# Routed attention groups of an eight-core fused layer: three-product split float32 against plain float32 projections and scores on 64-row tiles

## The chip, the cores and the metric

The kernel runs on the 8 NeuronCores of one Trainium2 chip. Each core computes one of 8 sequences (512 tokens, 256 channels) and shares nothing with the others. The metric is the device time of the slowest core in microseconds (us), the median over runs. Engines: PE = TensorE (PEld its weight loads), DVE = VectorE, ACT = ScalarE, POOL = GpSimd, SP = SyncE, which here only issues DMAs.

## The reference

A conditioned transformer block, a linear and local attention block, a quaternion rotation, and then the part that the change touches: a routed attention with 4 groups. Each group picks 256 query tokens and 128 key tokens by two learned logits, attends with 8 heads of 64 channels and one null key, and adds its output back to the tokens that it picked.

```
q_top, q_idx = jax.lax.top_k(q_logits, NQ)            # NQ = 256 of 512 tokens, per group
kv_top, kv_idx = jax.lax.top_k(kv_logits, NK)         # NK = 128
q = jnp.einsum('bgnd,ged->bgne', queries, w_q)        # d = 256, e = 8 heads * 64
kv = jnp.einsum('bgnd,ged->bgne', key_values, w_kv)
k = jnp.concatenate([nk, k], axis=-2)                 # one null key: 129 keys
attn = jax.nn.softmax(jnp.einsum('bghid,bghjd->bghij', q, k) * DH ** (-0.5), axis=-1)
o = jnp.einsum('bgne,gde->bgnd', o, w_out) * q_scores # then scatter-add and mean over the picks
```

All of it is float32.

## The kernel before, in words

There are two phases. `phase_dense` (up to 190 us of the profiled execution) does the first blocks. `phase_routed` does the rotation and the 4 groups. Every engine has a hand-written order of work, and semaphores tie them together; there is no scheduler.

TensorE takes a product either in plain float32 or in `float32r` (`F32R`), a shorter format. To keep precision with `F32R`, an operand is split: `hi` is the value rounded to `F32R`, `lo` the rest, and `three(hi_lo, other)` makes three products, hi*hi, hi*lo and lo*hi. `parts` adds up a list of products in one PSUM bank. Before, all the big products of a group go this way.

One group runs as follows (names and lines as in the listing).

- `one_hot` (L1358) makes the matrix `hot` that picks tokens: 4 token tiles, each with 256 query columns (L1365) and 128 key columns (L1367). DVE makes it for groups 0 and 1, POOL for 2 and 3.
- `gather` (PE, L1633) multiplies the rotated tokens, split as `x2_hi` and `x2_lo`, by `hot`: 4 products of 384 columns for each of 2 channel halves `d` and each part `c`. The parts have a bank each, and ACT copies them out as `xg_hi` and `xg_lo` (`gathered`); the second channel half waits for those copies.
- `query_proj`, `key_proj`, `value_proj` (PE, L1612 by way of `parts`): 24, 24 and 6 products with the split weights `w_hi`, `w_lo`. ACT makes `w_hi` (`high_weights`, L1431) and POOL `w_lo` (`low_weights`, L1395) from weights that SP loads in three pieces a group into two buffers.
- `queries`, `high_keys`, `null_keys` on ACT and `low_queries`, `low_keys` on DVE bring queries and keys from PSUM to SBUF as hi and lo. `kT_hi` and `kT_lo` hold two heads side by side on 128 rows, with zeros where the other head's rows are, so that one product of 258 columns gives the scores of two heads; POOL writes those zeros at the start of the phase (L1399).
- `scores(n, u)` (PE): call `u` of 4 gives 4 heads of one query tile, as 2 banks x 3 products. `maxima` (DVE, L1926) and `exps` (ACT, L1483) follow; POOL multiplies by the reciprocal sums (L1406).
- `to_keys` (transposes, L1698), `weigh` (L1726, values in plain float32 on two 64-column halves of the array), `output` (L1739, with `wo_hi` and `wo_lo`, split by ACT at L1467 and POOL at L1411) and `scatter` (L1751).

PE interleaves these: while group n is in its scores, group n+1 is gathered and projected. At the start of the phase PE also has `logit_row` (transposes, L1583), `rotate` (plain float32, L1765), `earlier_sums` (small bf16 products, L1591 and L1595) and `null_values` (L1605) in between.

```
            logit_row(3)
            for d in range(ND):
                for c in range(2):
                    gather(0, d, c)
                if d == 0:
                    null_values(1)
            earlier_sums(2)
            query_proj(0)
            earlier_sums(3)
            key_proj(0)
```

Of the kernel before, what the change touches and what calls it, by code (L numbers as in the profile page):

```python
# [6 lines left out]
F32 = mybir.dt.float32  # L7
# [6 lines left out]
P = 128  # L14
# [57 lines left out]
def phase_dense(nc, t, dr):  # L72

    with ExitStack() as ctx:
# [117 lines left out]
        def part(n):  # L193
# [27 lines left out]
            "lg_ps", "null_high")}  # L221
# [61 lines left out]
        def _(pool):  # L283
# [40 lines left out]
            pool.wait_ge(s["wall_loaded"], 16)  # L324
            pool.wait_ge(s["null_high"], 1)
            pool.tensor_tensor(t["nk_lo"][:, :, :], t["wall"][:, :, WC["nk"][0]:WC["nk"][1]],
                               t["nk_hi"][:, :, :].bitcast(F32), ALU.subtract).then_inc(t["null_low"], 1)
# [15 lines left out]
        def _(act):  # L343
# [128 lines left out]
            for m in range(NM):  # L472
                gate_tanh(m)
                if m:
                    gated_high(m - 1)
                if m == 2:
                    act.wait_ge(s["wall_loaded"], 16)
                    act.activation(t["nk_hi"][:, :, :], t["wall"][:, :, WC["nk"][0]:WC["nk"][1]], ACT.Copy)\
                        .then_inc(s["null_high"], 1)
# [775 lines left out]
def phase_routed(nc, t, dr):  # L1255

    with ExitStack() as ctx:
# [23 lines left out]
        w_raw = (t["raw_first"], sb("raw_second", [P, WS_N]))  # L1281
        w_hi = sb("w_hi", [P, 2, WS_N], F32R)
        w_lo = sb("w_lo", [P, 2, WS_N], F32R)
# [3 lines left out]
        kT_hi = sb("kT_hi", [P, NE, 2, S1], F32R)  # L1287
        kT_lo = sb("kT_lo", [P, NE, 2, S1], F32R)
        hot = sb("hot", [P, NT, W2], F32R)
        xg_hi = sb("xg_hi", [P, ND, W2], F32R)  # L1290
        xg_lo = sb("xg_lo", [P, ND, W2], F32R)
        score = sb("score", [P, 2, 4])
        qT_hi = sb("qT_hi", [P, NE, NQ], F32R)
        qT_lo = sb("qT_lo", [P, NE, NQ], F32R)
# [6 lines left out]
        wo_hi = sb("wo_hi", [P, NE, D], F32R)  # L1301
        wo_lo = sb("wo_lo", [P, NE, D], F32R)
# [26 lines left out]
        def ws(part, g, name):  # L1329
            a, b = WS[name]  # L1330
            return part[:, g % 2, a:b].rearrange("p (k n) -> p k n", k=ND)

        def piece(c):
            return slice(c * ND * E, (c + 1) * ND * E)

        last_wo_hi, last_wo_lo = (part[:, G % 2, 0:NE * D].rearrange("p (k n) -> p k n", k=NE) for part in (w_hi, w_lo))

        s = {n: ctx.enter_context(nc.semaphore("c_" + n)) for n in (
            "raw10", "raw11", "raw12", "x2_ps", "w_hi", "w_lo", "x2_hi", "x2_lo", "zeros",
            "gates_act", "gates_dve", "qT_high", "kT_high", "row_ps", "compared", "link", "sums_ps", "place",  # L1340
# [843 lines left out]
```

## Time and profile before

| | |
|---|---|
| median of 3 runs | 316.15 us (315.59 to 317.46) |
| profiled execution, span of its slowest core (2) | 316.7 us |
| spans of its 8 cores | 308.9 to 316.7 us |
| busy, core 2: PE, DVE, ACT, POOL | 294.5, 193.3, 171.8, 117.0 us |
| routed phase, core 2 | from 190.2 us to the end |

The page gives no other time for the profiled execution than its spans. A busy PE in it is not a PE at its peak, since products are pipelined and their ends are modelled; how fast PE goes is read from the distance between starts, or from the chain that ended last. The granted clock is the share of TensorE's full 2.4 GHz that it was given; 0.5 is its lower level, 1.2 GHz.

### The profile page before, as it was taken

The numbers are of one execution on the slowest core, as the hardware profiler recorded it, in microseconds if no ns is written. First come the engines' busy times: TensorE is split into PE (matmuls) and PEld (weight loads), VectorE is DVE, ScalarE is ACT, GpSimd is POOL, SyncE is SP. The second block draws the span as 40 slices with busy tenths as digits, with TensorE's granted clock in tenths as the row PEclk, the third lists the DMA queues.
The fourth block names the chain that finished last, engine by engine and source line by source line (L and its number), as shares of the span: only waits on it lengthen the run. The fifth ranks groups of instructions, "written<-read, shape, count | busy, mean of one in ns | idle before, by whom it ended". The sixth has DMA issues, their size and how long they took to land. (4 is left out here: it accounts for less than half of the span.)

```text
span 316.7 us, 5168 instructions; the slowest of 8 cores (308.9 to 316.7 us)
## 1 busy us (share of the span) xinstructions
PE 294.5 (93%) x1897; PEld 229.2 (72%) x1897; DVE 193.3 (61%) x458; ACT 171.8 (54%) x430; POOL 117.0 (37%) x79
## 2 busy tenths in 40 slices
PE   7499969998999999998999999698999999999995
PEld 5246745544546788887978877497897998898874
DVE  4727968777493664454697018928589448547553
ACT  2546766777881432223756215256984496584920
POOL 5435739200000160000264009144269659847200
PEclk9789998999999999999999999699999999999999
DMA  7973030000000660000000007414000000000001
GB/s 158 350 177 107 35 133 2 1 3 0 3 0 1 230 245 2 0 0 3 0 0 2 2 0 263 137 36 143 22 3 0 3 0 2 0 3 0 0 2 66
DMA packets 5576, 16.91 MB, mean 53 GB/s; under 512 B 544, under 2 KB 2336, under 8 KB 5168
## 3 DMA queue, kind: packets, MB, share of 16 engines
q1 hardware_dynamic: 5120, 13.45, 13.4%
q0 software_dynamic: 432, 3.15, 3.0%
q8 instruction: 15, 0.25, 0.3%
q14 instruction: 9, 0.07, 0.1%
HBM read 16.04 MB, written 0.52 MB: 52 GB/s over the span
## 5 line engine op out<-in xcount | busy, mean ns | idle before, releaser
L973 DVE TENSOR_REDUCE mtok<-ps 128x1 f32<-128x512 f32 x64 | 40.7, 685 | 11.4 <-PE ps L582 10.6
L390 ACT ACTIVATE p_t<-ps 128x512 f32<-128x512 f32 x64 | 34.2, 603 | 14.0 <-PE ps L608 13.7
L608 PE MATMUL ps<-stack_q,stack_k 128*128 128x512 f32 x64 | 25.6, 443 | 2.8 <-DMA stack_q<-mrow 2.6
L1483 ACT ACTIVATE p<-ps,fneg 128x129 f32<-128x129 f32 x64 | 22.6, 376 | 7.2 <-DVE fneg L1926 7.1
L582 PE MATMUL ps<-stack_k,stack_q 128*128 128x512 f32 x64 | 25.2, 428 | 0.6 <-DVE mtok L973 0.3
L1406 POOL TENSOR_TENSOR p<-p,frec 128x1032 f32<-128x1032 f32 x7 | 13.4, 1911 | 26.6 <-DVE frec L1934 26.6
L608 PEld LDWEIGHTS ps<-stack_q,stack_k 128*128 128x128 f32 x64 | 12.2, 197 | 14.8 <-ACT p_t L390 9.9
L1395 POOL TENSOR_TENSOR w_lo<-raw_second,w_hi 128x1024 fp32r<-128x1024 f32 x6 | 14.4, 2414 | 13.0 <-ACT w_hi L1431 13.0
L1612 PE MATMUL ps<-xg_hi,w_hi 128*128 128x256 f32 (+1 forms) x64 | 18.3, 286 | 0.1
L1876 DVE SCALAR_TENSOR_TENSOR not_after<-ps,logits,mask_b 128x512 bf16<-128x512 f32 (+3 forms) x32 | 15.5, 542 | 4.8 <-PE ps L1583 4.8
L1612 PE MATMUL ps<-xg_hi,w_lo 128*128 128x256 f32 (+1 forms) x64 | 17.7, 277 | 0.0
L1612 PE MATMUL ps<-xg_lo,w_hi 128*128 128x256 f32 (+1 forms) x64 | 17.7, 277 | 0.0
L622 PE MATMUL ps<-p_t,va 128*32 128x512 f32 x128 | 17.0, 604 | 0.4 <-ACT p_t L390 0.3
L582 PEld LDWEIGHTS ps<-stack_k,stack_q 128*128 128x128 f32 x64 | 12.5, 197 | 4.8 <-ACT stack_k L366 1.7
L406 ACT ACTIVATE tg<-ps 128x512 f32<-128x512 f32 x8 | 4.8, 597 | 20.5 <-PE ps L679 20.5
L1926 DVE TENSOR_REDUCE fneg<-ps 128x4 f32<-128x516 f32 x16 | 10.7, 688 | 8.2 <-PE ps L1612 8.1
L330 POOL TENSOR_TENSOR k_e<-k_pos,k_e 128x768 f32<-128x768 f32 x1 | 1.8, 1836 | 36.6 <-ACT k_e L497 36.6
L1395 POOL TENSOR_TENSOR w_lo<-raw_first,w_hi 128x1024 fp32r<-128x1024 f32 x6 | 14.1, 2381 | 0.0
L1483 ACT ACTIVATION_READ_ACCUMULATOR p<-ps,fneg 128x1 f32 x64 | 13.7, 214 | 0.0
L1060 DVE SCALAR_TENSOR_TENSOR gT<-tg,ps 128x512 f32<-128x512 f32 x8 | 5.5, 688 | 13.0 <-ACT tg L406 13.0
L293 POOL TENSOR_TENSOR small<-small 128x4 f32<-128x4 f32 x2 | 2.0, 1022 | 30.6 <-DVE small L1132 30.6
L1612 PEld LDWEIGHTS ps<-xg_hi,w_hi 128*128 128x128 f32 x64 | 12.1, 190 | 0.4 <-ACT xg_lo L1454 0.2
(312 smaller groups left out, 888.0 us busy)
## 6 DMA issues: line engine op xcount, KB each, us to landing
mlp_raw<-in_wm POOLq DMA_DIRECT2D x3, 1024.0 KB, 5.7
raw_first<-in_ws SPq DMA_DIRECT2D x6, 512.0 KB, 4.5
raw_second<-in_ws SPq DMA_DIRECT2D x6, 512.0 KB, 3.8
wall<-in_wc SPq DMA_DIRECT2D x1, 2120.0 KB, 12.5
wa<-in_wa SPq DMA_DIRECT2D x2, 512.0 KB, 7.9
wb_raw<-in_wb SPq DMA_DIRECT2D x1, 896.0 KB, 8.7
x<-in_x SPq DMA_DIRECT2D x1, 512.0 KB, 5.9
out<-x SPq DMA_DIRECT2D x4, 128.0 KB, 1.8
```

Source lines behind the costliest of these rows:

```text
L390: act.activation(p_t[:, step % 2, j, :], bank(later_bank(u)), ACT.Exp, scale=0.25)\
L582: pe.matmul(bank(u % 3), stack_q[:, h, c * P:(c + 1) * P], stack_k[:, h // 2, :], start=True, stop=True).then_inc(s["s_ps"], 1)
L608: pe.matmul(bank(later_bank(u)), stack_k[:, h // 2, kt * P:(kt + 1) * P], stack_q[:, h, :], start=True, stop=True).then_inc(s["st_ps"], 1)
L622: last = pe.matmul(bank(6)[STRIP * j:STRIP * (j + 1), :], va[:, kt, 4 * g + j, :], p_t[:, step % 2, j, :], start=(kt == 0), stop=(kt == NT ...
L973: dve.tensor_reduce(mtok[:, c, column:column + 1], bank(u % 3), AX, ALU.max).then_inc(s["smax"], 1)
L1060: dve.scalar_tensor_tensor(gT[:, m % 2, :], tg[:, m % 2, :], 1.0, bank(2 + m % 2), ALU.add, ALU.mult).then_inc(s["tg2_ready"], 1)
L1395: pool.tensor_tensor(w_lo[:, g % 2, piece(c)], w_raw[g % 2][:, piece(c)], w_hi[:, g % 2, piece(c)].bitcast(F32), ALU.subtract).then_inc(s[ ...
L1406: pool.tensor_tensor(p[:, c, :, :], p[:, c, :, :], frec[:, FH * c:FH * c + FH, None].to_broadcast([P, FH, S1]), ALU.mult).then_inc(s["p_re ...
L1483: act.activation(p[:, u // 2, h, :], bank(2 * (u % 2) + a // 2)[:, (a % 2) * S1:(a % 2 + 1) * S1], ACT.Exp, bias=fneg[:, c:c + 1], accum_o ...
L1612: last = pe.matmul(out, a, b, start=(k == 0), stop=(k == len(pairs) - 1))
L1876: dve.scalar_tensor_tensor(not_after[:, m % AHEAD, j, j * P:], bank(ROW_BANKS[m])[:, j * P:], logits[:, j, r:r + 1], mask_b[:, 0:L - j * P ...
L1926: dve.tensor_reduce(fneg[:, 4 * u:4 * u + 4].rearrange("p (a c) -> p a c", a=2), bank(2 * (u % 2), 2).rearrange("p (a n) -> p a n", a=2)[: ...
```

## The change

The gather is added up hi and lo into one bank for each channel half, so that PSUM holds the float32 tokens; ACT copies them out once, as float32 `xg`. Query, key and value projections multiply `xg` by the raw float32 weights, one plain product where there were three. Queries and keys stay float32 (`qT`, `kT`, no zeros, one copy each). Scores become plain float32 products on 64 rows, one for each head: the two heads of a 128-row block use row halves 0 to 63 and 64 to 127 and write to two banks. `w_hi`, `w_lo`, `low_queries`, `low_keys`, the split null keys and the zeros go away. Weights have a buffer for each group, and SP loads each group's in one DMA without waiting. Only `wo` is still split, by POOL alone, for all groups in buffers of their own: groups 0 and 1 at the start of the phase, 2 and 3 after POOL's one-hots. `exps` and `maxima` read the new places of the heads.

```diff
         def _(sp):
-            def raw(g):
-                for c in range(3):
-                    if g >= 2:
-                        sp.wait_ge(s["w_lo"], 3 * (g - 2) + c + 1)
-                    sp.dma_start(w_raw[g % 2][:, piece(c)], dr["ws"][g][:, piece(c)]).then_inc(s[f"raw{g % 2}{c}"], 16)
             for g in range(1, G):
-                raw(g)
+                sp.dma_start(w_raw[g][:, :], dr["ws"][g]).then_inc(s[f"raw{g}"], 16)
...
         def _(pool):
-            for part in (kT_hi, kT_lo):
-                pool.memset(part[:, :, :, :].bitcast(F32), 0.0).then_inc(s["zeros"], 1)
-            low_weights(0)
-            low_weights(1)
+            def output_weights(g):
+                pool.tensor_copy(wo_hi[:, g, :, :], wg(g, "wo", NE)).then_inc(s["wo_hi"], 1)
+                pool.wait_ge(s["wo_hi"], g + 1)
+                pool.tensor_tensor(wo_lo[:, g, :, :], wg(g, "wo", NE), wo_hi[:, g, :, :].bitcast(F32), ALU.subtract)\
+                    .then_inc(s["wo_lo"], 1)
+            pool.wait_ge(s["wall_loaded"], 16)
+            for g in range(2):
+                output_weights(g)
...
                 if n + 2 < G:
                     one_hot(pool, n + 2)
-                    low_weights(n + 2)
+                    output_weights(n + 2)
...
         def _(act):
             def gathered(n, d):
-                for c, part in enumerate((xg_hi, xg_lo)):
-                    act.wait_ge(s["xg_ps"], n * 4 + 2 * d + c + 1)
...
-                    act.activation(part[:, d, :], bank(5 - c)[:, 0:W2], ACT.Copy).then_inc(s["xg_ready"], 1)
+                act.wait_ge(s["xg_ps"], n * 2 + d + 1)
...
+                act.activation(xg[:, d, :], bank(5 - d)[:, 0:W2], ACT.Copy).then_inc(s["xg_ready"], 1)
...
-            high_weights(0)
             for c in range(2):
                 act.wait_ge(s["x2_ps"], c + 1)
...
                     null_keys(n + 1)
-                    output_weights(n)
-                    if n + 2 < G:
-                        high_weights(n + 2, [0])
-                    high_keys(n + 1)
-                    if n + 2 < G:
-                        high_weights(n + 2, [1, 2])
+                    keys(n + 1)
...
             def query_proj(n):
-                pe.wait_ge(s["xg_ready"], n * 4 + 4)
-                pe.wait_ge(s["w_lo"], 3 * n + 1)
+                pe.wait_ge(s["xg_ready"], n * 2 + 2)
+                pe.wait_ge(s[f"raw{n}" if n else "raw00"], 16)
...
-                                     [x for d in range(ND) for x in three(
-                                         (ws(w_hi, n, "wq")[:, d, e], ws(w_lo, n, "wq")[:, d, e]),
-                                         (xg_hi[:, d, 0:NQ], xg_lo[:, d, 0:NQ]))])
+                                     [(ws(n, "wq")[:, d, e], xg[:, d, 0:NQ]) for d in range(ND)])
...
             def scores(n, u):
...
                 for b in range(2):
                     e = 2 * (u % 2) + b
-                    q = [part[:, e, (u // 2) * P:(u // 2 + 1) * P] for part in (qT_hi, qT_lo)]
-                    k = [part[:, e, :, :].rearrange("p a n -> p (a n)") for part in (kT_hi, kT_lo)]
-                    last = parts(bank(2 * (u % 2) + b)[:, 0:2 * S1], three(q, k))
+                    for hh in range(2):
+                        rows = slice(64 * hh, 64 * hh + 64)
+                        last = pe.matmul(bank(2 * (u % 2) + hh)[:, b * S1:(b + 1) * S1],
+                                         qT[rows, e, (u // 2) * P:(u // 2 + 1) * P], kT[rows, e, :],
+                                         start=True, stop=True)
```

The order of instructions shows the change at two places. The first is POOL at the start of the routed phase, up to its first multiplication of probabilities. Before:

```order
L1399 MEMSET kT_hi 128x1032
L1399 MEMSET kT_lo 128x1032
L1395 TENSOR_TENSOR w_lo<-raw_first,w_hi 128x1024 x3
L1395 TENSOR_TENSOR w_lo<-raw_second,w_hi 128x1024 x3
L1406 TENSOR_TENSOR p<-p,frec 128x1032 x2
```

And in the changed kernel:

```order
L1367 CAST wo_hi<-wall 128x1024
L1369 TENSOR_TENSOR wo_lo<-wall,wo_hi 128x1024
L1367 CAST wo_hi<-wall 128x1024
L1369 TENSOR_TENSOR wo_lo<-wall,wo_hi 128x1024
L1379 TENSOR_TENSOR p<-p,frec 128x1032 x2
```

Two clears and six subtractions, which waited for ACT's `w_hi`, became two copies with a subtraction each, which wait for a load alone.

The second is PE in group 0, from the second half of the next group's gather to the beginning of the next group's query projection. Before (the six L1612 rows are the scores, `kT` and `qT` in three products for each of two banks):

```order
L1633 MATMUL ps<-hot,x_lo 128x384 x4
L1612 MATMUL ps<-kT_hi,qT_hi 128x258
L1612 MATMUL ps<-kT_lo,qT_hi 128x258
L1612 MATMUL ps<-kT_hi,qT_lo 128x258
L1612 MATMUL ps<-kT_hi,qT_hi 128x258
L1612 MATMUL ps<-kT_lo,qT_hi 128x258
L1612 MATMUL ps<-kT_hi,qT_lo 128x258
L1612 MATMUL ps<-xg_hi,w_hi 128x256
```

And in the changed kernel, from the first half of the gather on:

```order
L1618 MATMUL ps<-kT,qT 128x129 x4
L1565 MATMUL ps<-hot,x_hi 128x384 x4
L1565 MATMUL ps<-hot,x_lo 128x384 x4
L1618 MATMUL ps<-kT,qT 128x129 x4
L1546 MATMUL ps<-xg,raw 128x256 x8
```

Nothing changed its place on PE; six products of 258 columns became four of 129 on half the rows, and the 24 of the query projection became 8.

## Rows read from the trace of the kernel before

**Rows 1.** The head of the page: the profiled execution's span.
```profile
span 316.7 us, 5168 instructions; the slowest of 8 cores (308.9 to 316.7 us)
```

**Rows 2.** Stretches: length, busy of PE, PEld, DVE, ACT, POOL, granted clock, DMA, GB/s.
```profile
190.00:200.50 10.50, 7.41 (x70) 5.61 (x70) 8.95 (x27) 4.86 (x10) 8.85 (x5) 0.97 0.75 255
200.50:207.00 6.50, 6.48 (x31) 4.59 (x32) 5.12 (x20) 1.38 (x4) 0.00 (x0) 0.53 0.24 76
...
241.40:291.60 50.20, 50.08 (x388) 45.42 (x389) 30.00 (x61) 32.06 (x105) 37.05 (x24) 1.00 0.01 1
291.60:316.70 25.10, 20.87 (x150) 17.49 (x150) 12.99 (x25) 10.73 (x42) 1.91 (x1) 0.98 0.07 22
```

**Rows 3.** PE in order of time; in brackets its idle time before, and who ended it.
```profile
200.52 1.65 PE L1633 MATMUL ps<-hot,x_hi 128*128 128x384 f32 x4 [2.92 <-DVE hot L1367]
...
220.87 0.94 PE L1633 MATMUL ps<-hot,x_hi 128*128 128x384 f32 x4 [1.20 <-DVE hot L1367]
...
222.92 0.39 PE L1612 MATMUL ps<-kT_hi,qT_hi 128*128 128x258 f32 x1 [0.42 <-ACT p L1483]
223.15 0.28 PE L1612 MATMUL ps<-kT_lo,qT_hi 128*128 128x258 f32 x1
223.27 0.28 PE L1612 MATMUL ps<-kT_hi,qT_lo 128*128 128x258 f32 x1
```

**Rows 4.** DVE in order of time: one-hots of groups 0 and 1, and `x_lo`.
```profile
195.64 1.17 DVE L1365 TENSOR_SCALAR hot<-cr,place 128x256 fp32r<-128x256 f32 x1
196.73 2.36 DVE L1367 TENSOR_SCALAR hot<-cr,place 128x128 fp32r<-128x128 f32 x1
...
199.28 0.28 DVE L1367 TENSOR_SCALAR hot<-cr,place 128x128 fp32r<-128x128 f32 x1
...
200.39 1.28 DVE L1991 TENSOR_TENSOR x_lo<-ps,x_hi 128x512 fp32r<-128x512 f32 x2
...
216.92 2.43 DVE L1367 TENSOR_SCALAR hot<-cr,place 128x128 fp32r<-128x128 f32 x1
```

**Rows 5.** POOL in order of time: subtractions of the weights, and a copy of `wo`.
```profile
191.97 7.03 POOL L1395 TENSOR_TENSOR w_lo<-raw_first,w_hi 128x1024 fp32r<-128x1024 f32 x3
...
216.75 2.51 POOL L1395 TENSOR_TENSOR w_lo<-raw_second,w_hi 128x1024 fp32r<-128x1024 f32 x1 [1.55 <-ACT w_hi L1431]
...
287.29 1.04 POOL L1416 CAST w_hi<-wall 128x1024 fp32r<-128x1024 f32 x1
288.42 2.37 POOL L1418 TENSOR_TENSOR w_lo<-wall,w_hi 128x1024 fp32r<-128x1024 f32 x1
```

**Rows 6.** The chain that ended last: start, us, what; plain float32 counts two instructions a product.
```profile
191.25 1.73 PE ps L1765 x8
...
200.52 2.93 PE ps L1633 x8
...
208.08 3.09 PE ps L1612 x24
...
211.61 2.75 PE ps L1612 x24
...
223.92 1.39 PE ps L1633 x8
...
236.63 1.50 PE ps L1612 x6
238.13 0.44 PE ps L1705 x4
238.56 1.88 PE ps L1726 x16
...
241.37 1.65 PE ps L1612 x12
```

**Rows 7.** PE in order of time: context sums of the dense phase, and what follows.
```profile
160.02 1.64 PE L756 MATMUL ps<-vb,k_e 64*96 64x102 f32 x28
161.59 0.66 PE L744 MATMUL ps<-co,lp 128*128 128x128 f32 x4
```

More of the change, by code:

```diff
@@ L1279, in phase_routed @@
         sg = sb("sg", [P, NT, 2, G, 2], F32R)
-        w_raw = (t["raw_first"], sb("raw_second", [P, WS_N]))
-        w_hi = sb("w_hi", [P, 2, WS_N], F32R)
-        w_lo = sb("w_lo", [P, 2, WS_N], F32R)
+        w_raw = (t["raw_first"], *(sb(f"raw_{g}", [P, WS_N]) for g in range(1, G)))
         nvw = sb("nvw", [FH, G, D])
@@ L1327, in wg, with ws @@
             return wall[:, g, a:b].rearrange("p (k n) -> p k n", k=k)
-        def ws(part, g, name):
+        def ws(g, name):
             a, b = WS[name]
[L1331 to L1336, printed above, removed]
+            return w_raw[g][:, a:b].rearrange("p (k n) -> p k n", k=ND)
         s = {n: ctx.enter_context(nc.semaphore("c_" + n)) for n in (
-            "raw10", "raw11", "raw12", "x2_ps", "w_hi", "w_lo", "x2_hi", "x2_lo", "zeros",
-            "gates_act", "gates_dve", "qT_high", "kT_high", "row_ps", "compared", "link", "sums_ps", "place",
+            "raw1", "raw2", "raw3", "x2_ps", "x2_hi", "x2_lo", "null_keys",
+            "gates_act", "gates_dve", "row_ps", "compared", "link", "sums_ps", "place",
             "place_ps", "nvw_ps", "nvw_ready",
@@ L1420, in _ @@
                 if n + 2 < G:
                     one_hot(pool, n + 2)
-                    low_weights(n + 2)
+                    output_weights(n + 2)
         @block.scalar
         def _(act):
-            def high_weights(g, pieces=range(3)):
-                for c in pieces:
-                    act.wait_ge(s[f"raw{g % 2}{c}"], 16 * (g // 2 + 1))
-                    need(act, "v_ps", g - 1)
-                    act.activation(w_hi[:, g % 2, piece(c)], w_raw[g % 2][:, piece(c)], ACT.Copy)\
-                        .then_inc(s["w_hi"], 1)
@@ L1650, in key_proj @@
                 pe.wait_ge(s["qT_ready"], n * 2 + 1)
-                pe.wait_ge(s["w_lo"], 3 * n + 2)
+                pe.wait_ge(s[f"raw{n}" if n else "raw01"], 16)
                 for e in range(NE):
@@ L1654, in key_proj @@
                     last = parts(bank(4)[:, e * NK:(e + 1) * NK],
-                                 [x for d in range(ND) for x in three(
-                                     (ws(w_hi, n, "wk")[:, d, es], ws(w_lo, n, "wk")[:, d, es]),
-                                     (xg_hi[:, d, NQ:W2], xg_lo[:, d, NQ:W2]))])
+                                 [(ws(n, "wk")[:, d, es], xg[:, d, NQ:W2]) for d in range(ND)])
                 last.then_inc(s["k_ps"], 1)
@@ L1668, in value_proj @@
             def value_proj(n):
-                pe.wait_ge(s["kT_ready"], n * 2 + 2)
-                pe.wait_ge(s["w_lo"], 3 * n + 3)
-                parts(bank(4), [x for d in range(ND) for x in three(
-                    (xg_hi[:, d, NQ:W2], xg_lo[:, d, NQ:W2]),
-                    (ws(w_hi, n, "wv")[:, d, :], ws(w_lo, n, "wv")[:, d, :]))]).then_inc(s["v_ps"], 1)
+                pe.wait_ge(s["kT_ready"], n + 1)
+                pe.wait_ge(s[f"raw{n}" if n else "raw02"], 16)
+                parts(bank(4), [(xg[:, d, NQ:W2], ws(n, "wv")[:, d, :]) for d in range(ND)]).then_inc(s["v_ps"], 1)
             def scores(n, u):
```

124 lines of the change are left out of this document (34 added, 90 removed).

## The prediction

> **What bounds the kernel now.** I read the page's head, then TensorE (PE) by stretches, then its idle times in order of time, then the two engines that end those idle times, and last the chain that ended last for durations. The profiled execution is core 2's, with a span of 316.7 us [rows 1]; that is 0.55 us above the median of the runs, 316.15 us, so what I subtract from the one I subtract from the other. A measurement of this kernel can tell about 0.5% (1.6 us) from no change.
>
> The routed phase begins at 190 us. By stretches [rows 2], from 241.4 to 291.6 us PE is busy for 50.08 of 50.20 us, while VectorE (DVE) has 30.0, ScalarE (ACT) 32.1 and GpSimd (POOL) 37.1. So there only PE's own work counts: what the change takes from the other three is worth nothing in that stretch, and what it takes from or gives to PE is worth all of itself. PE waits in two other places. It sits idle for 2.92 us ahead of the first gather, and in group 0 for 1.20 and 0.42 us [rows 3]. The first two of these waits end with a DVE `hot` instruction. DVE's rows show why it is late [rows 4]: one `hot` half, which otherwise takes 0.28 us, took 2.36 us and ended at 199.09, and in group 0 another took 2.43 us and ended at 219.35. POOL's rows [rows 5] show the `w_lo` subtractions ending at those same moments: three from 191.97 to 199.00, one from 216.75 to 219.26. DVE's one-hots stand still while POOL subtracts. After the first wait comes a stretch at a granted clock of 0.53, 200.5 to 207 us [rows 2]: mostly the lower level, 1.2 GHz, after 2.92 us of idle PE.
>
 For 512 columns I take twice the 256-column pass, 0.43 us, as an estimate.
> - Query: 24 products (3.09 us, that is 24 x 0.12 [rows 3] and 0.21 of start-up) become 8, so 16 passes x 0.216 = 3.46, and the start-up: 3.67. Cost **+0.58**.
> - Key: 24 products of 128 columns (2.75 us) become 16 passes x 0.11 = 1.76, and 0.07 of start-up: 1.83. Gain **-0.92**.
> - Value: 6 products (1.50 us) become 4 passes x 0.43 = 1.72, and 0.11: 1.83. Cost **+0.33**.
>
> Together -0.01 us a group, so **0.0**: float32 projections buy PE nothing. The splitting that they spare ACT, DVE and POOL is hidden under PE in groups 1 and 2.
>
> **Scores.** Each call (4 a group) now has 4 products of 129 columns on 64 rows: 8 passes. If the two row halves run side by side, that is 4 pairs x 0.11 = 0.44 us. The nearest row says that they do: the dense phase's context sums are float32 on 64 rows, alternate between the halves and between banks, and 28 passes of 102 columns start within 161.59 - 160.02 = 1.57 us, 0.056 us each, where 102/256 x 0.216 = 0.086 us is what one alone would take [rows 7]. Changing the shape of the array costs something, though. The weighted values, 16 passes of 256 columns in two column halves, took 1.88 us, 0.15 over 8 x 0.216 [rows 6]; coming back is not told apart by a row, and I take half as much again, an estimate: 0.22 us for in and out. The Trainium skill ("TensorEngine Tiling (Array Packing)", Key Properties) states that changing the tiling mode drains TensorE. A full drain would be a product's latency less its pitch, 0.28 - 0.12 = 0.16 us each way [rows 3], 0.32 in and out; that would make the whole sum some 1.1 us smaller than with the measured 0.22. The row decides.
>
> A group has three visits (calls 0 and 1 stand together): 16 pairs x 0.11 + 3 x 0.22 = 2.42 us. Before, 12 products took 1.65 us [rows 6], so a group of 24 took 3.30. Gain 0.88 in each of groups 0 to 2. In the last group PE is busy for only 20.9 of the last 25.1 us [rows 2], and its later scores wait for exponentials, so I count 0.1. Sum **-2.7 us**. Bounds: -4.9 with free shape changes (three groups x 1.54, and 0.3), and +3.5 where the halves take turns (a group is 32 x 0.11 + 0.66 = 4.18 us, 0.88 more than now, four times).
>
> **The start of the phase.** POOL no longer clears `kT` and waits for `w_hi`; it now copies and subtracts `wo` for groups 0 and 1 at once. Such a copy took 1.04 us and such a subtraction 2.37 us [rows 5]: from 190.16, two of each and 0.1 for their link end near 197.1. DVE's first `hot` starts at 195.64 [rows 4], so it is still held, to 197.1 in place of 199.0; its other halves follow at their own pace. Gain 1.9, of which I count **-1.5 us**, because `x_lo` (1.28 us for two) stands behind the one-hots on DVE and becomes what the gather's second half waits for. Bounds: 0, if POOL's four instructions are stretched by DVE, and -3.0, the whole wait.
>
> ACT's three `w_hi` copies ahead of `x_hi`, the null-key split in the dense phase and SP's pieces cost and give nothing here: `x_hi` waits for the rotation, which PE does no earlier. SP now issues three loads of 1.5 MB without waits. At the 255 GB/s of that stretch [rows 2] all 4.7 MB are in after 18.5 us, at 209, and the first third at 196; group 1's query, which wants it, stands behind group 0's key projection, now at 211.6 us [rows 6]. Only the stores stand behind them in SP's queue.
>
> **Group 0.** POOL is idle while DVE writes the one-hots of group 1 (no `w_lo` is left there), so the 1.20 us of wait goes entirely. The 0.42 us before scores(0, 2) waits for the first exponentials; these start earlier by the shorter scores, and I count 0.3 of it. **-1.5 us**; bounds 0 and -1.62.
>
> **Clock.** In the slow stretch half a gather took 2.93 us where group 0's later half took 1.39 [rows 6]. At 0.53 for 6.5 us [rows 2], at most 6.5 x 0.47 = 3.0 us come back if the half clock does not happen, and 0 if it does. The wait ahead of it shrinks from 2.9 to about 1.4 us, near the 1.20 us wait of group 0, behind which half a gather took those 1.39 us. That speaks for a gain, though the work just before (transposes, one-column sums) stays as it is. Part of a gain would meet the `x_lo` wait. I take **-1.0 us**.
>
> **Sum.** 0.0 - 2.7 - 1.5 - 1.5 - 1.0 = -6.7 us: 316.7 becomes 310.0, and 316.15 becomes **309.5 us**. The second half of `xg`, `qT` and `kT` on ACT and DVE goes too (the two-step hand-over ahead of query, key and value projections). Where PE had other work in its queue it is worth nothing; the cover is the transposes and rank sums that already stand between the steps. Were that cover gone, each hand-over would show about 1 us.
>
> **Rivals.**
> - *The halves take turns.* Two products on different rows might not overlap with 128 stationary columns (the row that shows overlap has 96). Then scores lose 3.5 rather than gain 2.7: 309.5 + 6.2 = 315.7 us, no change. Against it stands [rows 7]. Chance 0.06.
> - *Another engine becomes the bound.* With less on PE, the exponentials and the reductions ahead of them might set each group's pace, and the 2.7 us of scores would turn into waits on ACT: 309.5 + 2.7 = 312.2 us. Against it: 32.1 us of ACT in 50.2 [rows 2]; for it, the 0.42 us wait on ACT that is there already. Chance 0.14.
> - *Slower: unhidden weight loads on the row tiles.* Place: the scores line. If on 64-row tiles each pass also waited for its own weights, a pass would cost 0.22 us (a load the length of a 128-column pass, then the pass), and nothing would overlap: 32 x 0.22 + 0.66 = 7.7 us a group against 3.30, +17.6 over four groups in place of -2.7: 309.5 + 20.3 = 329.8 us. It decides the sign once a pass costs more than about 0.115 us with no overlap: 128 passes and 2.6 us of shape changes then use up the 13.2 us of now and the other gains, 4.0 us. Chance 0.05.
> - *The change does little where it counts.* The first wait and the half clock stay (POOL still holds DVE) and only scores and group 0 gain: 316.15 - 4.2 = 312.0 us. Chance 0.15, and faster all the same.
>
> **How the numbers follow.** The forecast's own case, 309.5 within about 2.5 us, has 0.60. The range is **305.3 to 313.0**. Its low end adds free shape changes (2.2) and the rest of the clock (2.0) to the forecast's gains; its high end takes in the second and the fourth rival, with 0.8 for runs that differ. Outside lie the first and the third, 0.11, and some of the tails. Faster by over 0.5% (below 314.6): 0.60 + 0.14 + 0.15 = 0.89, less 0.01 for a tail: **0.88**. Within 0.5%: **0.07**. Slower: **0.05**.
>
> **What would show it.** Right: float32 query 3.5 to 3.8 us, key 1.8, value 1.8; scores starting in pairs a few ns apart, 0.6 to 0.7 us for a lone call; the `hot` wait of group 0 gone; the wait ahead of the first gather 1 to 1.5 us, with the `hot` that is held ending at POOL's second `wo_lo`; PE still busy without gaps in groups 1 and 2. Wrong: score passes 0.11 us apart one by one; PE waiting for ACT's exponentials in groups 1 and 2; a half clock as long as now or in new places; `raw` landing late.

## The result, and the profile after

The changed kernel takes **313.36 us** (median of 20 runs) against 316.61 us for the kernel before, run beside it: ratio **0.9872**, 95% interval 0.9845 to 0.9899. So it is faster by 1.3%. The ratio compares executions in the chip's faster state alone, while the medians are over all 20 (five of the changed kernel's were in a slower state), so it is not their quotient. Carried over to the 316.15 us of the first runs this is 312.1 us (311.2 to 313.0), inside the range but near its upper end; the median itself, 313.36, lies 0.36 above it, and 3.9 above the forecast of 309.5.

The head of the changed kernel's page, from an execution of 313.29 us:

```profile
span 311.4 us, 5000 instructions; the slowest of 8 cores (305.8 to 311.4 us)
PE 293.7 (94%) x1857; PEld 221.7 (71%) x1857; DVE 175.9 (56%) x442; ACT 148.3 (48%) x390; POOL 89.6 (29%) x67
```

Time less span is 1.9 us here, and 1.8 to 1.9 in the profiled executions of all ten experiments. The execution of before with a span of 316.7 [rows 1] therefore took some 318.6 us (an estimate), 2 us above that kernel's median.

Which core is the slowest is mostly decided ahead of the routed phase. That phase begins between 184.4 and 190.2 us on the cores of the kernel before and between 184.7 and 190.3 us in the changed one, and core 2 begins last in both (up to there its granted clock was 0.97 and 0.96 in the mean; on core 0 of the kernel before, which begins at 184.5, it was 1.00). So what the change does on a core that begins early can stay hidden in the time, and the stages below say more than the spans.

PE is as busy as before (293.7 us, before 294.5), although DVE, ACT and POOL each lost 17 to 27 us. So most of the work that was taken off those three stood beside work of PE. The next table places the gain. Each stage runs from the first product of one step to the first of the next (a group ends with the end of its `weigh`); the numbers come from the starts in each trace, and groups 0 to 2 agree within 0.05 us on all 8 cores of a run.

| stage, us | before | changed | forecast of the difference |
|---|---|---|---|
| phase start to first gather, no half clock in it | 10.3 | 8.6 | -1.5 |
| the same, half clock in it | 10.5 (3 cores) | 9.4 (5 cores) | |
| gather to query projection, no half clock | 5.3 | 5.0 to 5.3 (all 8) | |
| the same, half clock in it | 6.1 to 7.6 (5 cores) | none | -1.0 |
| query to first scores | 10.00 | 10.14 | 0.0 |
| group 0 | 22.37 | 20.60 | -1.5 - 0.9 |
| groups 1 and 2 | 51.11 | 50.81 | -1.8 |
| last group, no half clock | 25.2 | 25.1 | -0.1 |
| the same, half clock in it | none | 26.7, 28.2 (2 cores) | |

In core 2 the span fell by 5.3 us: 3.3 at the start (-0.90 to the gather, -2.56 after it, +0.15 to the scores), 1.77 in group 0, and only 0.4 in everything behind; the phase itself began 0.13 us later.

**The start.** POOL in order of time in the changed kernel, then DVE (columns as in [rows 4, 5]):

```profile
190.31 1.04 POOL L1367 CAST wo_hi<-wall 128x1024 fp32r<-128x1024 f32 x1 [17.98 <-POOLq L75]
191.42 2.35 POOL L1369 TENSOR_TENSOR wo_lo<-wall,wo_hi 128x1024 fp32r<-128x1024 f32 x1
193.72 1.04 POOL L1367 CAST wo_hi<-wall 128x1024 fp32r<-128x1024 f32 x1
194.84 2.36 POOL L1369 TENSOR_TENSOR wo_lo<-wall,wo_hi 128x1024 fp32r<-128x1024 f32 x1
```
```profile
197.45 0.35 DVE L1346 TENSOR_SCALAR hot<-cr,place 128x256 fp32r<-128x256 f32 x1
...
199.29 1.28 DVE L1907 TENSOR_TENSOR x_lo<-ps,x_hi 128x512 fp32r<-128x512 f32 x2
200.49 0.17 DVE L1910 TENSOR_SCALAR sigmoids<-sigmoids 128x32 f32<-128x32 f32 x1
```

The second `wo_lo` ends at 197.20 us (forecast 197.1). In core 2 the one-hots start after POOL is done, and none is held for 2.4 us as in [rows 4]. PE on two cores, core 2 first, which has a half clock ahead of the gather, then core 3, which has none there:

```profile
199.76 0.94 PE L1565 MATMUL ps<-hot,x_hi 128*128 128x384 f32 x4 [0.34 <-ACT x_hi L1440]
```
```profile
193.79 0.97 PE L1565 MATMUL ps<-hot,x_hi 128*128 128x384 f32 x4 [1.22 <-DVE hot L1348]
194.99 0.97 PE L1565 MATMUL ps<-hot,x_lo 128*128 128x384 f32 x4 [0.22 <-DVE x_lo L1907]
```

The wait of 2.92 us [rows 3] became 0.34 or 1.22 us. Where it is 1.22, a `hot` still ends it, and `x_lo` then ends the next, as forecast; where it is 0.34, the rotation itself was slower (at the lower clock level) and `x_hi` comes last. In group 0 the wait of 1.20 us ahead of the gather is gone, and the next one, 0.42 us before, is still there (core 2):

```profile
217.95 0.72 PE L1618 MATMUL ps<-kT,qT 64*128 64x129 f32 x8 [0.30 <-ACT p L1426]
```

**PE's steps.** The chain that ended last in core 2 of the changed kernel (columns as in [rows 6]; L1546 projections, L1565 gather, L1618 scores, L1669 `output`):

```profile
192.00 2.80 PE ps L1695 x8
...
199.76 1.84 PE ps L1565 x8
...
213.25 1.72 PE ps L1546 x4
...
236.44 1.09 PE ps L1618 x16
237.53 1.62 PE ps L1669 x12
...
242.37 0.65 PE ps L1618 x8
243.01 1.58 PE ps L1565 x8
...
246.50 1.41 PE ps L1565 x8
247.91 0.65 PE ps L1618 x8
248.56 3.65 PE ps L1546 x16
...
253.09 1.79 PE ps L1546 x16
...
257.38 1.82 PE ps L1546 x4
```

Query 3.65, key 1.79, value 1.82 us: forecast 3.67, 1.83, 1.83. Half a gather behind the start's wait takes 1.84 us, not 2.93. Sixteen score passes take 1.09 us and eight take 0.65, so eight more cost 0.44: 0.055 us each, at the pace of [rows 7]. The two row halves do run side by side. But 0.65 is 0.21 over those 0.44, and the step *behind* a visit to the row tiles (a run of score products between other steps) is longer too: 1.58 us of gather against 1.41 behind `scatter`.

**A new wait.** POOL, then PE, in group 1 of core 2; group 2 shows the same 24.8 us later:

```profile
252.89 1.91 POOL L1379 TENSOR_TENSOR p<-p,frec 128x1032 f32<-128x1032 f32 x1 [4.09 <-DVE frec L1850]
```
```profile
254.95 0.38 PE L1642 MATMUL ps<-co,p 128*8 128x128 f32 x2
```

The key projection's last pass starts at 254.60 in the trace, so the null transposes could start a pass of 0.11 us later, at 254.71. They want POOL's probabilities, which are done at 254.80, and start at 254.95: 0.24 us of PE are lost, in group 1 and again in group 2.

**An old wait that went.** In group 1 the chain of the kernel before left PE for ACT and DVE: the value projection waited for `kT_lo`, the lo part of the split keys, and PE lost 0.24 us ahead of it (0.69 us from the start of the last routing products to its own, where group 2 has 0.45). The prediction had counted this two-step hand-over as hidden. In group 2 there is no such wait, and in the changed kernel in neither.

```profile
261.98 0.71 DVE kT_lo L1914
262.69 0.04 issue
262.73 1.66 PE ps L1612 x6
```

**A half clock in the last group.** There PE waits twice for exponentials (core 2 here, where the clock stayed up), and on cores 3 and 4 the clock fell at that place. A stretch of core 3 (columns as in [rows 2]) shows 0.52 granted:

```profile
289.87 0.72 PE L1618 MATMUL ps<-kT,qT 64*128 64x129 f32 x8 [0.22 <-ACT p L1426]
291.27 0.72 PE L1618 MATMUL ps<-kT,qT 64*128 64x129 f32 x8 [0.68 <-ACT p L1426]
```
```profile
286.50:293.60 7.10, 7.10 (x32) 6.22 (x32) 3.09 (x7) 3.81 (x17) 1.27 (x1) 0.52 0.00 1
```

Core 3's last group took 28.2 us and core 4's 26.7, where the others took 25.1 to 25.7. A core that the clock hits there can become the slowest one, as core 7 did in the experiment with two visits.

### The profile page after: what moved, and what is told of

Same layout as the page of the kernel before. It is cut to its first block and busy times, and to the rows that moved or that the text cites. A ratio compares the mean times of both kernels' runs of the same rounds, so it can differ in the third digit from the quotient of the medians.

```text
span 311.4 us, 5000 instructions; the slowest of 8 cores (305.8 to 311.4 us)
## 1 busy us (share of the span) xinstructions
PE 293.7 (94%) x1857; PEld 221.7 (71%) x1857; DVE 175.9 (56%) x442; ACT 148.3 (48%) x390; POOL 89.6 (29%) x67
## 5 line engine op out<-in xcount | busy, mean ns | idle before, releaser
L385 ACT ACTIVATE p_t<-ps 128x512 f32<-128x512 f32 x64 | 34.2, 602 | 15.3 <-PE ps L599 15.1
L573 PE MATMUL ps<-stack_k,stack_q 128*128 128x512 f32 x64 | 25.7, 434 | 0.6 <-DVE mtok L964 0.3
L1546 PE MATMUL ps<-xg,raw 128*128 128x256 f32 (+1 forms) x96 | 17.0, 330 | 0.0
L1546 PEld LDWEIGHTS ps<-xg,raw 128*128 128x128 f32 x96 | 14.5, 191 | 1.5
L1618 PEld LDWEIGHTS ps<-kT,qT 64*128 64x128 f32 x128 | 8.1, 187 | 4.9 <-issue 2.8
L1618 PE MATMUL ps<-kT,qT 64*128 64x129 f32 x128 | 10.4, 290 | 1.2 <-ACT p L1426 1.2
L359 ACT ACTIVATE stack_q<-ps 64x512 fp32r<-64x512 f32 x16 | 9.4, 589 | 3.4 <-PE ps L550 3.2
L417 ACT ACTIVATE lp<-ps,small 128x256 f32<-128x256 f32 x16 | 7.4, 472 | 5.6 <-DVE small L1067 5.5
```

Source lines behind the costliest of these rows:

```text
L385: act.activation(p_t[:, step % 2, j, :], bank(later_bank(u)), ACT.Exp, scale=0.25)\
L573: pe.matmul(bank(u % 3), stack_q[:, h, c * P:(c + 1) * P], stack_k[:, h // 2, :], start=True, stop=True).then_inc(s["s_ps"], 1)
L1546: last = pe.matmul(out, a, b, start=(k == 0), stop=(k == len(pairs) - 1))
L1618: last = pe.matmul(bank(2 * (u % 2) + hh)[:, b * S1:(b + 1) * S1], qT[rows, e, (u // 2) * P:(u // 2 + 1) * P], kT[rows, e, :], start=True, ...
```

## The experiments

My theory after the result: PE's steps barely changed in sum, and the gain came from POOL letting go of DVE. Rivals: the shorter scores or the float32 projections carry it. The stages of all kernels, with ratios to the kernel before in the same runs:

| kernel | median | ratio, 95% interval | group 0 | groups 1+2 | routed phase, 8 cores |
|---|---|---|---|---|---|
| before | 316.0 to 317.4 | 1 | 22.37 | 51.11 | 124.5 to 126.5 |
| changed | 313.36 | 0.9872 (0.9845 to 0.9899) | 20.60 | 50.81 | 120.6 to 123.7 |
| scores only | 314.50 | 0.9927 (0.9890 to 0.9964) | 21.61 | 50.16 | 122.1 to 125.3 |
| projections only | 312.81 | 0.9865 (0.9810 to 0.9920) | 21.33 | 51.31 | 121.4 to 122.2 |
| scores on 128 rows | 314.03 | 0.9917 (0.9880 to 0.9955) | 21.16 | 52.36 | 122.9 to 124.0 |
| two visits | 313.76 | 0.9859 (0.9785 to 0.9933) | 20.14 | 50.81 | 120.4 to 123.3 |
| before, POOL held off | 312.38 | 0.9885 (0.9836 to 0.9935) | 20.73 | 51.11 | 119.7 to 121.5 |
| changed, `wo` later | 311.77 | 0.9848 (0.9793 to 0.9902) | 20.60 | 50.81 | 119.4 to 121.8 |
| changed, kept busy | 311.62 | 0.9869 (0.9824 to 0.9913) | 20.60 | 50.81 | 120.6 to 121.8 |
| combined | 310.10 | 0.9797 (0.9741 to 0.9852) | 20.09 | 49.75 | 117.9 to 119.8 |
| combined, busy at the start | 311.06 | 0.9800 (0.9738 to 0.9862) | 20.09 | 49.75 | 117.8 to 120.0 |
| before, POOL held off, busy at the start | 311.05 | 0.9825 (0.9768 to 0.9882) | 20.73 | 51.11 | 119.7 to 121.5 |

The expectations read groups 1 and 2 from group 1's first score call, 0.9 us later than the table, which begins with the end of group 0's `weigh`. Counted their way: before 50.2, changed 49.9, scores only 49.3, projections only 50.6, scores on 128 rows 51.6, two visits 50.0 us.

**Scores only.** The kernel before with only the score part of the change; projections, `w_lo` on POOL and all splitting of weights stay. With the split keys POOL's two clears at the start of the phase go too. In `scores`:

```diff
-                    last = parts(bank(2 * (u % 2) + b)[:, 0:2 * S1], three(q, k))
+                    for hh in range(2):
+                        rows = slice(64 * hh, 64 * hh + 64)
+                        last = pe.matmul(bank(2 * (u % 2) + hh)[:, b * S1:(b + 1) * S1],
+                                         qT[rows, e, (u // 2) * P:(u // 2 + 1) * P], kT[rows, e, :],
+                                         start=True, stop=True)
```

> The kernel before with only the scores changed: queries and keys plain float32 with one copy each, scores on 64-row tiles in two banks, null keys copied once; projections and the gather stay split. Read over groups 1 and 2 together (first score call of group 1 to the end of group 2's weighted values, PE never waiting): 50.2 us before, 49.9 in the changed kernel. Theory (each visit to the 64-row tiles costs some 0.4 us of PE, 0.2 in and 0.2 out, so the scores themselves give only 0.25 us a group): 49.7 us, and the whole about 1 us faster, since the wait of group 0 on POOL's subtractions stays. Rival (the scores give 0.85 us a group, as forecast, and the float32 projections eat it): 48.5 us, and about 2.7 us faster.

Groups 1 and 2 lost 0.56 and 0.39 us, not 0.88 each, and no wait for POOL's probabilities showed. The 49.3 us lie between theory (49.7) and rival (48.5); in group 1 the old wait ahead of the value projection went as well, so group 2's 0.39 is the cleaner price of the scores. The time fell by more than the theory said (0.9927, where 1 us would be 0.997), and not by the scores alone: without POOL's clears the hold ended 0.5 us earlier (9.8 us to the gather on the core without a half clock), and no core had a half clock behind the gather. Against this, five of eight cores had one in the last group (26.6 to 28.2 us).

**Projections only.** The changed kernel with the scores of before; POOL's clears of the padded keys wait for group 0's one-hots, so that they do not hold those:

```diff
-                    for hh in range(2):
...
+                    q = [part[:, e, (u // 2) * P:(u // 2 + 1) * P] for part in (qT_hi, qT_lo)]
+                    k = [part[:, e, :, :].rearrange("p a n -> p (a n)") for part in (kT_hi, kT_lo)]
+                    last = parts(bank(2 * (u % 2) + b)[:, 0:2 * S1], three(q, k))
```

> The changed kernel with the split scores of before (three products of 258 columns on zero-padded keys, hi and lo of queries and keys); gather, projections, weights and the output's split as changed. Groups 1 and 2 together: theory (projections are neutral on PE, query +0.55, key -0.84, value +0.31): 50.2 us. Rival (projections cost what the scores gave): 51.6 us. In both the wait of group 0 on POOL is gone; DVE and ACT have the two-step hand-over again. Whole: 2 to 4 us faster than before by the theory, no faster than 1.5 us by the rival.

The time is that of the changed kernel although the scores are the old ones. Groups 1 and 2 are 0.20 us *longer* than before, nearer the theory than the rival; the new wait for POOL is in each of them. The gain lies in the start (8.6 to 9.4 us to the gather, 5.0 to 5.3 behind it, on all cores, and 9.65 from the query to the first scores) and in group 0.

**Scores on 128 rows.** The changed kernel, scores in plain float32 on zero-padded keys, so that the array keeps its shape (POOL's clear waits for the one-hots here too):

```diff
-                        last = pe.matmul(bank(2 * (u % 2) + hh)[:, b * S1:(b + 1) * S1],
-                                         qT[rows, e, (u // 2) * P:(u // 2 + 1) * P], kT[rows, e, :],
-                                         start=True, stop=True)
+                    last = pe.matmul(bank(2 * (u % 2) + b)[:, 0:2 * S1], qT[:, e, (u // 2) * P:(u // 2 + 1) * P],
+                                     kT[:, e, :, :].rearrange("p a n -> p (a n)"), start=True, stop=True)
```

> The changed kernel with plain float32 scores on all 128 rows (two heads side by side in zero-padded keys, 2 products of 258 columns a call), so that the array never changes its shape for the scores. 4 passes of 0.217 are 0.87 us a call, against 0.44 side by side. Groups 1 and 2 together: theory (0.4 us for each of 3 visits a group): 49.9 + 2 x (1.72 - 1.2) = 50.9 us. Rival (0.22 us a visit as forecast): 49.9 + 2 x (1.72 - 0.66) = 52.0 us.

Groups 1 and 2 became 1.55 us longer. The chain of this kernel prices the way out of a visit (L1623 scores, L1572 gather, L1553 query):

```profile
243.52 0.98 PE ps L1623 x4
244.50 1.41 PE ps L1572 x8
...
249.22 0.87 PE ps L1623 x4
250.09 3.45 PE ps L1553 x16
...
262.86 1.94 PE ps L1623 x8
```

Behind scores that keep the shape the gather takes 1.41 us and the query 3.45; behind row tiles they took 1.58 and 3.65. So leaving the tiles costs 0.17 to 0.20 us, beside 0.21 for entering them: **0.4 us a visit**, against products at their undisturbed pace. The stage total says less. It came out half way between theory (50.9) and rival (52.0): 0.78 us a group were lost, where four full-row calls should cost 1.72 us more than four on row tiles, less three visits. That makes a visit worth 0.31 us. The difference lies in the full-row calls, some of which start late as well: 0.98 us in the chain above where the next call takes 0.87, and 1.94 for two adjacent calls at a pace of 1.74. So a visit costs 0.4 us in itself, and 0.3 beside the alternative.

**Two visits.** The changed kernel with calls 2 and 3 adjacent, behind the gather, in groups 0 to 2:

```diff
-                scores(n, 2)
                 if n:
                     gather(n + 1, 0, 0)
                     gather(n + 1, 0, 1)
                     scatter(n - 1)
                 gather(n + 1, 1, 0)
                 gather(n + 1, 1, 1)
+                scores(n, 2)
                 scores(n, 3)
```

> The changed kernel with score calls 2 and 3 of groups 0 to 2 next to each other, behind the next group's gather, so that a group visits the 64-row tiles twice and not three times. Groups 1 and 2 together: theory (0.4 us a visit): 49.1 us; rival (0.22): 49.45 us. If the later exponentials become a wait, PE shows idle time ahead of the transposes or the key projection and the gain is lost.

A visit less gave 0.46 us in group 0 and 0.28 in group 1, and group 2 became 0.28 longer, so that groups 1 and 2 together stayed where they were (0.45 to 0.8 us less was expected). There PE waited 0.67 us ahead of the first transposes for probabilities that stood behind DVE's four additions of the null token (1.68 us), a wait that the merged calls uncovered. The price of a visit is therefore read from groups 0 and 1 alone.

**Before, POOL held off.** The kernel before with two waits added, and nothing else:

```diff
                     need(pool, "v_ps", g - 1)
+                    if g == 0 and c == 1:
+                        pool.wait_ge(s["hot"], 8)
+                    if g == 1 and c == 2:
+                        pool.wait_ge(s["hot"], 16)
```

> The kernel before, with one edit: two of POOL's weight subtractions in group 0 and one in group 1 wait until DVE has written its one-hots; nothing else changes. Theory (POOL holds DVE's one-hots, and that alone makes the first gather and group 0's gather late): no one-hot over 0.5 us; the 1.20 us wait in group 0 goes, so group 0 falls from 22.37 to 21.0-21.3 us; the first gather waits under 1.5 us instead of 2.9 on undisturbed cores; groups 1 and 2 stay at 26.27 and 24.84 within 0.1. Time 1.5 to 3.5 us under the kernel before (313 to 315). Rival (POOL's delay only moves: the query projection then waits for the late subtractions): group 0 shrinks, but the stretch from the first gather to the first scores grows by 1 us or more, and the time stays at 316 to 317.

Two added waits gave 0.9885, which cannot be told from the whole change's 0.9872. Core 2 of this kernel, POOL, DVE and PE:

```profile
188.31 2.37 POOL L1399 TENSOR_TENSOR w_lo<-raw_first,w_hi 128x1024 fp32r<-128x1024 f32 x1
193.98 4.74 POOL L1399 TENSOR_TENSOR w_lo<-raw_first,w_hi 128x1024 fp32r<-128x1024 f32 x2 [3.30 <-DVE hot L1367]
```
```profile
191.97 0.35 DVE L1365 TENSOR_SCALAR hot<-cr,place 128x256 fp32r<-128x256 f32 x1
...
193.81 1.28 DVE L1995 TENSOR_TENSOR x_lo<-ps,x_hi 128x512 fp32r<-128x512 f32 x2
195.01 1.39 DVE L1998 TENSOR_SCALAR sigmoids<-sigmoids 128x32 f32<-128x32 f32 x1
```
```profile
194.28 0.94 PE L1637 MATMUL ps<-hot,x_hi 128*128 128x384 f32 x4 [0.34 <-ACT x_hi L1502]
```

No one-hot is held; the gather comes 7.75 us after the phase's start instead of 10.3 (9.4 on the two cores with a half clock there), no core has a half clock behind it, and group 0 lost 1.64 us, more than expected. The rival, late subtractions ahead of the query, did not come: from gather to scores it is 15.0 us, in the kernel before 15.3 without a half clock.

**Changed, `wo` later.** One line: POOL's `output_weights(0)` and `(1)` wait for group 0's one-hots.

```diff
             pool.wait_ge(s["wall_loaded"], 16)
+            pool.wait_ge(s["hot"], 8)
             for g in range(2):
```

> The changed kernel, with POOL's two copies and two subtractions of wo held until DVE has written group 0's one-hots. Theory (in the changed kernel POOL still holds the first one-hots, as forecast, and on the cores where the half clock falls ahead of the gather another wait, for x_hi, has taken its place): the stretch from the phase's start to the first gather falls from 8.63 to about 7.6 us on cores without a half clock there and stays at 9.4 within 0.2 on those with one; all later stages unchanged; time 0 to 1 us under the changed kernel (312.4 to 313.4). Rival (POOL's hold is no longer on the path anywhere): no stage changes by over 0.1 us.

The two cores without a half clock ahead of the gather reach it after 7.75 us instead of 8.63; the other six take 9.3 to 9.4. So the changed kernel still had 0.9 us of POOL's hold in it, on those cores where nothing else came later. Its time cannot be told from the changed kernel's (0.9848 and 0.9872). Beside the kernel before with POOL held off, this one tells what the new formats are worth when the hold is gone in both: without half clocks 119.4 against 119.75 us of routed phase, **0.4 us** (one profiled execution each).

**Changed, kept busy.** One product of 512 columns ahead of the third, two ahead of the fourth score call of the last group, read by nobody:

```diff
                     output(n - 1, [0])
+                    keep_warm(1, 4)
                     scores(n, 2)
+                    keep_warm(2, 4)
                     scores(n, 3)
```

> The changed kernel, with three added products whose result nobody reads (512 columns, float32r): one ahead of the third, two ahead of the fourth score call of the last group, where TensorE waits 0.39 and 0.85 us for exponentials. Theory (these two waits bring on the half clock in the last group, which takes back 1.6 or 3.1 us on the cores it hits): no core shows a half clock between the last group's start and 4 us before the end; the last group takes 25.0 to 25.4 us on all 8 cores, against 25.1 to 28.2 in the changed kernel; time 0.5 to 2 us under it (311.4 to 312.9). Rival (the half clock there comes from outside, whatever TensorE does): cores with 26.7 or 28.2 us remain, and the time is the changed kernel's plus 0 to 0.4 us.

All cores took 25.1 to 25.9 us in the last group. Core 3 over the same step (columns as above):

```profile
288.00:295.00 7.00, 6.77 (x56) 5.83 (x54) 4.52 (x9) 4.46 (x20) 1.71 (x1) 1.00 0.00 1
```

In the kernels on row tiles without these products the half clock fell there on 11 of 32 core executions (none in the run with `wo` later), with them on 0 of 24, and on 0 of 40 where the scores keep the shape. That supports the theory; for the time the interval is too wide to tell 311.62 from the changed kernel.

**Combined.** The changed kernel with three of the edits above (two visits, `wo` later, kept busy), the null token moved ahead on DVE, and one routing product ahead of the null transposes:

```diff
+                route_scores(n + 1, 0)
                 null_to_rows(n)
-                for c in range(3):
-                    route_scores(n + 1, c)
-                    if c < 2:
-                        to_keys(n, 1, c)
+                for c in range(2):
+                    to_keys(n, 1, c)
+                    route_scores(n + 1, c + 1)
```

> The changed kernel with five edits together: wo split after group 0's one-hots; calls 2 and 3 of the scores adjacent in groups 0 to 2 (one visit to the row tiles less in each); DVE's four additions of the null token ahead of group 2's third maxima, where DVE was idle; one routing product ahead of the null transposes, in the 0.24 us wait for POOL's probabilities; and the three added products of the last group. Theory (visits cost about 0.4 us each, the new wait 0.24, the half clock up to 3.1): group 0 20.1, group 1 25.5, group 2 24.3 to 24.5, last group 25.0 to 25.4 on all cores, so 1.3 to 1.5 us less in groups 0 to 2 than the changed kernel, and 310 to 311.5 us in all. Rival (the exponentials set the pace once visits are merged): a wait for p of 0.5 us or more ahead of the first transposes in groups 1 and 2, groups no shorter than in the changed kernel, and 312.5 to 313.5 us.

Groups 0 to 2 came out at 20.09, 25.46 and 24.29 us on every core: 1.57 under the changed kernel. In the chain the null transposes now follow without a wait:

```profile
250.12 1.79 PE ps L1547 x16
251.91 0.34 PE ps L1593 x4
252.25 0.25 PE ps L1643 x2
```

By its median it is the fastest version run, 2.0% under the kernel before; its interval overlaps with those of its parts. With the 0.24 us of the wait taken off, groups 1 and 2 gained 0.32 and 0.26 us by the visit less, again 0.3 rather than 0.4.

**Busy at the start.** Two kernels, the combined one and the one before with POOL held off, each with two more unread products at the end of the dense phase, where PE waits for the logits.

```diff
             last.then_inc(s["lg_ps"], 1)
+            keep_warm(2, 3)
```

> The combined version (wo split later, two visits, null token earlier, one routing product earlier, three added products in the last group), with two more products whose result nobody reads at the end of the dense phase, in the 0.69 us in which TensorE waits for the logits. Theory (this wait, behind sixteen products of 8 columns, brings on the half clock that cost 1.5 to 1.7 us on three of eight cores in the combined version): start to first gather 7.7 to 7.9 us on all cores, no half clock between 184 and 192 us; routed phase 117.8 to 118.4 us on all cores; time 0 to 1.5 us under the combined version, 308.6 to 310.1. Rival (too little to hold the clock, or the clock falls for another reason): some cores keep 9.2 to 9.5 us there, and the time is the combined version's within 0.4 us.

> The kernel before with POOL's subtractions held off DVE's one-hots, and the same two added products at the end of the dense phase: the old formats, with both disturbances of the phase's start taken away. Theory (the new formats are worth 0.4 us of the routed phase, and the rest of the change's gain was POOL and DVE): routed phase 119.7 to 120.2 us on all cores, about 1.9 above the combined version with the same two products; time 311 to 312.2, at or under the changed kernel's. Rival (the float32 formats carry the gain, and the run with POOL held back was lucky): time 313 us or more, clearly behind the changed kernel.

The first theory fell: core 1 of the first kernel still shows the lower level right behind that place, and 9.43 us to the gather.

```profile
185.40:188.80 3.40, 3.40 (x13) 2.93 (x12) 2.96 (x11) 0.00 (x0) 0.00 (x0) 0.50 0.83 271
```

Two of eight cores there and three of eight in the second kernel kept the half clock, so the wait for the logits as such was not what it hangs on, or two products were too few. The second kernel, with the old formats, took 311.05 us, 0.9825; the rival, that the float32 formats carry the gain, has nothing left for it. Its routed phase took the expected 119.7 to 119.9 us on the five cores without a half clock, not on all eight.

## Why the prediction was right, and where it missed

- **That it would be faster, by POOL and DVE at the start.** Right in mechanism and near in size. To the gather -1.5 forecast, -1.7 without a half clock, -0.9 in core 2; the hold by POOL, its end at 197.1 and `x_lo` as the next wait came as written. In core 2 the wait fell to 0.34 us because the rotation ran at the lower level and `x_hi` came last. The experiment with POOL held off shows that POOL's hold alone gives what the change gives.
- **Group 0's waits, -1.5.** Right for the hold, whose part of group 0 is 1.64 us in that experiment. Of the wait for the exponentials, 0.42 us before, 0.30 is left in the changed kernel, where 0.3 was counted as gained. With the scores, group 0 gained 1.77 us, not 2.4.
- **The clock, -1.0.** The half clock behind the gather went on all 8 cores (core 2 gained 2.56 us there). But five cores have one ahead of the gather now, for 0.8 us, against three before, and two cores had one in the last group, for 1.6 and 3.1 us. I had named "a half clock in new places" as a sign of being wrong, and had given it no term.
- **Projections, 0.0.** Right within 0.1: query, key and value came within 0.04 us of the forecast durations. Part of the query's 3.65 us is the way out of the row tiles; behind plain float32 scores that keep the shape it is 3.45. In effect the projections cost about 0.1 us: group 2 with projections only is 0.32 us longer than before, and 0.24 of that is the new wait.
- **Scores, -2.7: the term that was mis-sized.** The failed step is "0.22 us for in and out", with the 0.88 us a group that it gave. A visit cost 0.4 us. Three visits take 16 x 0.11 + 3 x 0.4 = 2.96 us in place of 2.42. The 3.30 us that I set against them was too much as well: it doubled a row of two adjacent calls [rows 6], whose 0.21 of start-up the two single calls behind them do not pay in full. By the experiment with scores only, a group gains 0.39 us (group 2; group 1's 0.56 holds the old wait ahead of the value projection). In the changed kernel 0.24 of that goes to the new wait for POOL, which comes because the key projection is 0.9 us quicker. I had looked for such waits at ACT's exponentials, and none is there in groups 1 and 2. Groups 1 and 2 together gained 0.30 us where 1.76 was forecast: 0.8 from the scores and some 0.2 from the old wait, less 0.5 for the new one and 0.2 for the projections. The steps that held in the main (the hold, the clock, group 0's wait) were 4.0 of the forecast's 6.7 us.
- **"The row decides".** The row with weighted values showed a way in of 0.15 us; the way out was my guess, and it costs about as much as the way in. The Trainium skill ("TensorEngine Tiling (Array Packing)", Key Properties) states that a change of tiling mode drains TensorE. The 0.32 us that I had estimated for that from [rows 3] came closer than 0.22 to what the runs show, 0.3 to 0.4.
- **The start point.** I took 6.7 us off the median because the profiled span stood 0.55 us above it. A span is not a time: with the 1.9 us around it that execution was about 2 us above its kernel's median, since core 2, the core that began last, also had, with core 5, the longest half clock behind the gather (7.55 us to the query projection, where the others had 5.3 to 6.85). A gain worked out on that execution (5.3 us there) counts that bad luck as something the change removes; the medians differ by 3.25. That is about half of the miss of 3.9 us; it is an account of one execution, and no run tests it.
- **Luck.** Carried over, the result is 312.1 us, and two rivals had 312.2 and 312.0. Neither came as written: no exponentials set the pace of groups 1 and 2 (the new wait is for POOL, and 0.24 us a group), and the first wait and the half clock behind it did go. That the number fits them, and that it lies inside the range at all, is partly luck: the largest term, the scores, gave less than half of what was forecast (0.39 us a group in place of 0.88).

What stays open is why the half clock falls ahead of the gather on some cores and not on others; no run here took it away.

## What to carry to other kernels

Before a change of formats is credited, look for what it moves by the way: here an engine off the path (POOL) held another (DVE), and two added waits gave what a rewrite of all projections and scores gave. Count every change of the array's shape on both sides, the entering step and the step behind it, and put visits together. When one step on the bound engine gets shorter, look at once for which other engine's result it will now ask too early.

## What the runs showed of the hardware

- While a POOL subtraction ran from SBUF to SBUF, DVE's `hot` and `sigmoids`, from SBUF to SBUF too, stood still: `sigmoids` of 128x32 took 1.39 us beside POOL's subtraction and 0.17 alone, while `x_lo`, which reads PSUM, ran at its 1.28 us for two. The Trainium skill ("SBUF — State Buffer", SBUF: two separate sides) describes the port pair that the two share as an exclusive lock on which the loser waits for the whole instruction; the trace agrees, with a `hot` half of 0.28 us that took 2.36 and 2.43 us and ended within 0.1 us of POOL's subtraction [rows 4, 5].
- Plain float32 products of 129 columns on the two 64-row halves ran side by side, at 0.055 us a pass. A detour to them cost 0.4 us against undisturbed products, and half of it was paid by the step behind: 0.17 to 0.20 us on a gather or a query projection.
- Two waits in a row on PE, with 0.22 and 0.68 us of idle time in core 2's rows, went together with a half clock on 11 of 32 core executions, and three unread products in them with none in 24.
